# Expert mixture: gathers ordered ahead of scatters, residual rows moved into the norm; a spectral product and operand splits placed in the experts' blocks

## What was changed

In the mixture's loop GpSimd issues the gathers of tile j + 3 before the scatters of tile j. The first four 128-row pieces of the residual, and the spare rows, are made while VectorE works on the norm's reciprocal, go into the work buffers and are stored from there; the other stores wait until the first tile's rows have been gathered. Eight of the 32 place matrices are made on GpSimd in place of VectorE. The spectral product and the split before the chosen expert, and the split and the zeroing before the two-of-eight stage, move into the experts' own blocks, tile by tile, ahead of their loops; the experts' weight transfers and weight splits are in the same block on other engines.

```diff
@@ -719,23 +719,6 @@
                         does[what](*which)
 
 
-def split(c, tag, src, hi, lo):
-
-    nc = c.nc
-    rounded, rest = c.sem(f"{tag}_sp_rounded"), c.sem(f"{tag}_sp_rest")
-    with nc.Block() as block:
-        @block.scalar
-        def _(act):
-            for k in range(KD):
-                nc.scalar.activation(hi[:, k, :], src[:, k, :], ACT.Copy).then_inc(rounded, 1)
-
-        @block.vector
-        def _(dve):
-            for k in range(KD):
-                dve.wait_ge(rounded, k + 1)
-                nc.vector.tensor_tensor(lo[:, k, :], src[:, k, :], hi[:, k, :].bitcast(F32), ALU.subtract).then_inc(rest, 1)
-
...
@@ -777,11 +760,11 @@
         with nc.Block() as block:
             @block.sync
             def _(sp):
+                lead.sync(sp)
+
                 def body(r):
                     for s in range(2):
                         unit = source(sp, r, s)
-                        if load_extra:
-                            load_extra(sp, r, s, unit, q)
                         for p in range(3):
                             n = 3 * s + p
                             sp.wait_ge(q["raw_free"], r * 6 + n + 1)
...
@@ -810,6 +793,7 @@
 
             @block.tensor
             def _(pe):
+                lead.tensor(pe)
                 pe.sem_inc(q["unit_done"], 2)
 
                 def body(r):
@@ -820,6 +804,8 @@
                     def up(n):
                         s, i, m = steps[n]
                         t0 = tiles[s][i]
+                        if m == 0:
+                            pe.wait_ge(lead.split, KD * (t0 // TT + 1))
                         if n >= 2:
                             pe.wait_ge(q["prod"], r * SB + n + 1)
                         for p in range(2):
@@ -856,6 +842,7 @@
 
             @block.scalar
             def _(act):
+                lead.scalar(act)
                 act.sem_inc(q["down"], RING)
 
                 def body(r):
...
                             last = finish(dve, r, s, o, t0, c.bank[2 * (tile % 2) + o][:, :], q)
-                        if last is dve:
-                            dve.sem_inc(q["y_done"], 1)
-                        else:
-                            last.then_inc(q["y_done"], 1)
-                        if load_extra and (tile + 1) % len(tiles[0]) == 0:
-                            dve.wait_ge(q["y_done"], 2 + r * TB + tile + 1)
-                            dve.sem_inc(q["extra_free"], 1)
+                        last.then_inc(q["y_done"], 1)
 
                     for n in range(SB):
@@ -932,19 +911,43 @@
                 rolled(dve, body)
 
 
+class Cleared:
+
+
+    def __init__(self, c, hi, lo):
+        self.c, self.nc, self.hi, self.lo = c, c.nc, hi, lo
+        self.zeroed, self.rounded, self.split = (c.sem(f"m2_{n}") for n in ("zeroed", "rounded", "split"))
+
+    def sync(self, sp):
+        pass
+
+    def tensor(self, pe):
+        pass
+
+    def scalar(self, act):
+        for t in range(NT):
+            for k in range(KD):
+                tile = slice(t * TT, (t + 1) * TT)
+                self.nc.scalar.activation(self.hi[:, k, tile], self.c.x[:, k, tile], ACT.Copy).then_inc(self.rounded, 1)
+
+    def vector(self, dve):
+        for t in range(NT):
+            for k in range(KD):
+                tile = slice(t * TT, (t + 1) * TT)
+                dve.wait_ge(self.rounded, t * KD + k + 1)
+                self.nc.vector.tensor_tensor(self.lo[:, k, tile], self.c.x[:, k, tile], self.hi[:, k, tile].bitcast(F32),
+                                             ALU.subtract).then_inc(self.split, 1)
+        for k in range(KD):
+            self.nc.vector.memset(self.c.h[:, k, :], 0.0).then_inc(self.zeroed, 1)
+        dve.wait_ge(self.zeroed, KD)
+
+
 def two_of_eight(c, A):
 
     nc = c.nc
-    zeroed = c.sem("m2_zeroed")
     with ExitStack() as ctx:
         x_hi = c.sb("m2_x_hi", [P, KD, N], F32R, ctx=ctx)
         x_lo = c.sb("m2_x_lo", [P, KD, N], F32R, ctx=ctx)
-        split(c, "m2", c.x, x_hi, x_lo)
-        with nc.Block() as block:
-            @block.vector
-            def _(dve):
-                for k in range(KD):
-                    nc.vector.memset(c.h[:, k, :], 0.0).then_inc(zeroed, 1)
 
         def source(sp, r, s):
 
...
-            @block.tensor
-            def _(pe):
-                for t in range(NT):
-                    for o in range(KD):
-                        n = t * KD + o
-                        if n >= 4:
-                            pe.wait_ge(added, n - 3)
-                        for k in range(KD):
-                            last = nc.tensor.matmul(c.quad[n % 4], freq_mat[:, k, o * P:(o + 1) * P],
-                                                    c.h[:, k, t * TT:(t + 1) * TT], start=k == 0, stop=k == KD - 1)
-                        last.then_inc(mm, 1)
-
-            @block.vector
-            def _(dve):
-                dve.wait_ge(loaded, 16)
-                for t in range(NT):
-                    for o in range(KD):
-                        n = t * KD + o
-                        dve.wait_ge(mm, n + 1)
-                        x = c.x[:, o, t * TT:(t + 1) * TT]
-                        nc.vector.scalar_tensor_tensor(out=x, in0=c.quad[n % 4], scalar=bias[:, o:o + 1], in1=x,
-                                                       op0=ALU.add, op1=ALU.add).then_inc(added, 1)
+        gated_mlp(c, "m2", 8, 3, tiles, source, ACT.Gelu_apprx_tanh, x_hi, x_lo, Cleared(c, x_hi, x_lo), finish=finish)
+
+
+class Spectral:
+
+
+    def __init__(self, c, A, freq_mat, hi, lo, offset):
+        self.c, self.nc, self.A, self.freq_mat, self.hi, self.lo, self.offset = c, c.nc, A, freq_mat, hi, lo, offset
+        names = ("loaded", "mm", "added", "rounded", "split")
+        self.loaded, self.mm, self.added, self.rounded, self.split = (c.sem(f"sp_{n}") for n in names)
+
+    def sync(self, sp):
+        sp.dma_start(self.offset[:, :], self.A["L0_ffn_bias"]).then_inc(self.loaded, 16)
+
+    def tensor(self, pe):
+        for t in range(NT):
+            for o in range(KD):
+                n = t * KD + o
+                if n >= 4:
+                    pe.wait_ge(self.added, n - 3)
+                for k in range(KD):
+                    last = self.nc.tensor.matmul(self.c.bank[n % 4], self.freq_mat[:, k, o * P:(o + 1) * P],
+                                                 self.c.h[:, k, t * TT:(t + 1) * TT], start=k == 0, stop=k == KD - 1)
+                last.then_inc(self.mm, 1)
+        pe.wait_ge(self.added, NT * KD)
+
+    def scalar(self, act):
+        for t in range(NT):
+            for k in range(KD):
+                tile = slice(t * TT, (t + 1) * TT)
+                act.wait_ge(self.added, t * KD + k + 1)
+                self.nc.scalar.activation(self.hi[:, k, tile], self.c.x[:, k, tile], ACT.Copy).then_inc(self.rounded, 1)
+
+    def vector(self, dve):
+        dve.wait_ge(self.loaded, 16)
+
+        def rest(t):
+            for k in range(KD):
+                tile = slice(t * TT, (t + 1) * TT)
+                dve.wait_ge(self.rounded, t * KD + k + 1)
+                self.nc.vector.tensor_tensor(self.lo[:, k, tile], self.c.x[:, k, tile], self.hi[:, k, tile].bitcast(F32),
+                                             ALU.subtract).then_inc(self.split, 1)
+
+        for t in range(NT):
+            for o in range(KD):
+                n = t * KD + o
+                dve.wait_ge(self.mm, n + 1)
+                x = self.c.x[:, o, t * TT:(t + 1) * TT]
+                self.nc.vector.scalar_tensor_tensor(out=x, in0=self.c.bank[n % 4], scalar=self.offset[:, o:o + 1], in1=x,
+                                                    op0=ALU.add, op1=ALU.add).then_inc(self.added, 1)
+            if t:
+                rest(t - 1)
+        rest(NT - 1)
 
 
 TG = 4
 GT = T // TG
 
 
...
-        gated_mlp(c, "m1", HB, 1, tiles, source, ACT.Silu, x_hi, x_lo, c.h, bias=bias, finish=finish)
+        gated_mlp(c, "m1", HB, 1, tiles, source, ACT.Silu, x_hi, x_lo, Spectral(c, A, freq_mat, x_hi, x_lo, offset),
+                  bias=bias, finish=finish)
 
 
 H = 32
@@ -1955,6 +1975,7 @@
 ROWS_OUT = N + 2 * P
 ROUND = float(3 << 22)
 DEPTH = 3
+MINE = 24
 ROW = D + 2 * CHOICES
 C_LANE, C_NEW, C_TOKEN = 0, P, P + E * BLOCKS
 C_SPARE, C_RANK = C_TOKEN + BLOCKS, C_TOKEN + BLOCKS + LANES
@@ -2018,6 +2039,7 @@
         def place(b):
             return places[b // 24][:, b % 24, :]
         x_rows = cen[:, :, :, :].rearrange("p t k n -> p (t k n)").rearrange("p (t d) -> p t d", d=D)
+        x_first = work[:, 0:2, :].rearrange("p a (t d) -> p (a t) d", d=D)
         lane = const[:, C_LANE:C_LANE + P]
         fresh = const[:, C_NEW:C_NEW + E * BLOCKS]
         token = const[:, C_TOKEN:C_TOKEN + BLOCKS]
@@ -2048,19 +2070,23 @@
                         sp.dma_start(raw[:, j % 2, p * PART:(p + 1) * PART], A["L1_ffn_experts"][e, p, :, :])\
                             .then_inc(raw_in[j % 2][p], 16)
 
+                sp.wait_ge(s["x_ev"], 2)
```

(93 more changed lines are left out.)

## The program it belongs to

```python
# layer 0, after attention
def _L0_cond2_ref(...):            # two of eight gated MLPs per batch row, plus a shared one
    out, _ = jax.lax.scan(step, jnp.zeros_like(x), (skill_gate, skill_up, skill_down, dense_w.T))
    return out + _gemma_mlp(x, shared_gate, shared_up, shared_down)
def _L0_ffn_ref(x, w_freq_real, w_freq_imag, bias):
    x_freq = jnp.fft.fft(x, axis=-1)
    y_freq = jnp.einsum('bnd,do->bno', x_freq, w)
    return jnp.real(jnp.fft.ifft(y_freq, axis=-1)) + bias
x = x + _L0_ffn_ref(_L0_cond2_ref(x, ...), ...)
# layer 1 begins: one expert per batch row
out = (silu(x @ wu + bu) * (x @ wg + bg)) @ wd + bd
...
# the last step
def moe_ff(x, gate_w, w1, w2, w3):
    scores = xf @ gate_w
    topk_scores, topk_idx = jax.lax.top_k(scores, TOPK)      # TOPK = 2 of 8
    topk_probs = jax.nn.softmax(topk_scores, axis=-1)
    ...
    h = jax.nn.silu(jnp.einsum('td,edh->eth', xf, w1)) * jnp.einsum('td,edh->eth', xf, w2)
    out_e = jnp.einsum('eth,ehd->etd', h, w3)
    return jnp.einsum('etd,te->td', out_e, weight)
h = layernorm(x, ln2_scale, ln2_shift)
x = x + moe_ff(h, gate_w, w1, w2, w3)
```

## The kernel as it stood

| | us |
|---|---|
| median of 3 executions | 2554.84 |
| lowest, highest | 2551.22, 2556.3 |
| profiled execution, its own time | 2552.16 |
| its span | 2550.1 |
| PE (TensorE) busy | 2071.1 (81%) |
| DVE (VectorE) busy | 1598.5 (63%) |
| ACT (ScalarE) busy | 854.1 (33%) |
| POOL (GpSimd) busy | 424.3 (17%) |

### Profiler output for the unedited kernel

How to read it: one execution, slowest core, us unless ns; L and a number is a source line. 1 busy time by engine, 2 the same in 40 slices (tenths; PEclk the granted TensorE clock), 3 DMA queues, 4 the chain that set the end, 5 groups by cost and what they waited for, 6 DMA issues and landing times. The chain is left out here.

```text
span 2550.1 us, 32208 instructions
## 1 busy us (share of the span) xinstructions
PE 2071.1 (81%) x11288; PEld 1420.5 (56%) x11288; DVE 1598.5 (63%) x3510; ACT 854.1 (33%) x1587; POOL 424.3 (17%) x316
## 2 busy tenths in 40 slices
PE   7899998599999977767663856566999998977776
PEld 4466664488888754434332423323566653977776
DVE  4676771445453335799999999945667752644453
ACT  2255553223232222511211111122455552544443
POOL 0010110623240030001111000100101110143343
PEclk9799999799999988888877988787899999888888
DMA  4111110311010011000000000001111100655553
GB/s 151 44 34 45 33 35 1 116 46 61 25 49 0 0 50 73 9 9 1 9 9 17 9 9 0 0 17 43 42 45 33 46 16 5 193 147 150 133 147 65
DMA packets 52448, 122.19 MB, mean 48 GB/s; under 512 B 14224, under 2 KB 25232, under 8 KB 49488
## 3 DMA queue, kind: packets, MB, share of 16 engines
q1 hardware_dynamic: 42704, 107.40, 14.0%
q0 software_dynamic: 8832, 12.16, 2.9%
q10 hardware_dynamic: 768, 0.79, 0.1%
HBM read 84.09 MB, written 10.52 MB: 37 GB/s over the span
## 5 line engine op out<-in xcount | busy, mean ns | idle before, releaser
L672 DVE CUSTOM_DVE_ANT_0 a_junk<-pair,a_mask 128x512 f32<-128x512 f32 (+3 forms) x768 | 394.3, 551 | 187.7 <-PE pair L519 184.1
L633 ACT ACTIVATE a_prob<-pair 128x512 f32<-128x512 f32 (+3 forms) x768 | 328.9, 496 | 306.4 <-PE pair L543 303.2
L543 PE MATMUL pair<-a_qx,a_kx 98*128 98x512 f32 (+3 forms) x768 | 265.8, 393 | 6.6 <-ACT a_prob L633 6.4
L519 PE MATMUL pair<-a_kx,a_qx 96*128 96x512 f32 (+3 forms) x768 | 246.7, 392 | 22.0 <-DMA a_qx<-a_comp 17.9
L741 PE MATMUL pair<-m_x_hi,m_w_lo 128*128 128x512 f32 x448 | 179.1, 400 | 49.2 <-POOL m_w_lo L805 47.2
L924 DVE TENSOR_TENSOR m_h<-pair,m_g 128x512 f32<-128x512 f32 x96 | 66.4, 691 | 221.4 <-PE pair L743 220.2
L1265 PE MATMUL pair<-h_stream,r_w_kz 128*128 128x512 f32 x192 | 103.5, 692 | 118.9 <-DVE r_region L1671 113.4
L475 POOL TENSOR_SCALAR_AFFINE_SELECT a_prob<-a_prob 128x512 f32<-128x512 f32 x128 | 81.2, 634 | 699.3 <-ACT a_prob L633 699.3
L519 PEld LDWEIGHTS pair<-a_kx,a_qx 96*128 96x128 f32 x768 | 150.8, 204 | 69.9 <-DVE a_mx_raw L672 28.1
L543 PEld LDWEIGHTS pair<-a_qx,a_kx 98*128 98x128 f32 x768 | 143.2, 193 | 74.3 <-ACT a_prob L633 38.7
L742 PE MATMUL pair<-m_x_hi,m_w_hi 128*128 128x512 f32 x448 | 177.7, 397 | 0.0
(11 more groups left out here) (302 smaller groups left out, 4233.4 us busy)
## 6 DMA issues: line engine op xcount, KB each, us to landing
mx_raw<-in_L_ffn_experts SPq DMA_DIRECT2D x69, 512.0 KB, 4.3
m_raw<-in_L_cond_experts SPq DMA_DIRECT2D x18, 1024.0 KB, 4.8
a_kx<-a_comp SPq DMA_DIRECT2D x96, 128.0 KB, 2.4
a_qx<-a_comp SPq DMA_DIRECT2D x360, 32.0 KB, 2.0
r_w_ring<-in_r_q_w SPq DMA_DIRECT2D x8, 512.0 KB, 3.9
m_raw<-in_L_cond_experts SPq DMA_DIRECT2D x6, 512.0 KB, 3.3
token_rows<-mx_h_rows SPq DMA_DIRECT2D x2, 1040.0 KB, 7.3
x_stream<-in_x SPq DMA_DIRECT2D x1, 2048.0 KB, 11.3
```

The costliest lines, as they stand in the source:

```text
L519: nc.tensor.matmul(first_bank[t % FR][:, 0:c1 - c0], qx[0:PRODUCT, m % 2, a, i * P:(i + 1) * P], kx[0:PRODUCT, m % 3, a // 2, c0:c1], star ...
L543: nc.tensor.matmul(score_bank[t % SR][:, q0:TT], kx[0:ROWS, n % 3, a // 2, j * P:(j + 1) * P], qx[0:ROWS, n % 2, a, h * TT + q0:(h + 1) * ...
L633: nc.scalar.activation(prob[:, i % RING, a, q0:TT], score_bank[t % SR][:, q0:TT], ACT.Exp, scale=SCALE).then_inc(s["b_exp"], 1)
L672: nc.vector.tensor_tensor_reduce(out=junk[:, t % 2, 0:cols], in0=first_bank[t % FR][:, 0:cols], in1=mask[:, m0:m0 + cols], scale=1.0, scal ...
```

## Forecast, written ahead of the run

The mixture's loop was taken to be bound by TensorE waiting for gathered rows, not by any engine's work. Gains of 94 + 16 + 9 + 3 = 122 us led from 2554.8 to 2433 us, between 2405 and 2470 us.

## On the chip

The edit saved 5.6% of the run time.

The changed kernel takes 2410.02 us (2407.33 to 2414.42) against 2554.15 us (2551.22 to 2556.3), four executions each: 0.9438 of the time, 95% interval 0.942 to 0.9456, or 144 us less. The forecast of 2433 us lies 23 us too high; the way, the range and the ranking of the terms held.

A forecast was written before the change was run, and what follows sets the result against it.

The forecast's parts named there:

- TensorE's wait for gathered rows: Mixture's loop: TensorE stands still 3.99 us a tile until the gather lands; gathers issued ahead of the scatters should remove it.
- The loop's new length: Mixture's loop: 10.2 us a tile in place of 14.9, a gain of 4.7 us in each of 20 tiles, 94 us.
- The fear of stretched landings: Mixture's loop: transfers need 8.1 us a tile and fit closely, and the scatters' and gathers' landings will stretch.
- the slow case: Mixture: GpSimd holds scatters back, transfers saturate near 0.80, loop stays at 15 us; with slower place matrices and crowded norm, 2562 us.
- The share of the clock: Mixture's loop: TensorE's own 11.1 us a tile at granted clock 0.84 becomes 9.8 us at the first tiles' 0.95.
- The chosen expert: Chosen expert: x split, weight loads and split run under the spectral product; 15 us go, plus 1 us of clock.
- The two-of-eight stage: Two-of-eight stage: only the split, about 6 us, and some of the zeroing go, an estimate of 9 us.
- The mixture's head: Head of the mixture: eight place matrices on another engine and a shorter residual, against a possible broadcast delay, give 3 us.

## Review

### Why the prediction was right, and where its sizes were off

The main cause is the mixture's loop. Its gathers of token rows were issued behind the two scatters of the tile three before, and with three row slots that closed a cycle: turn of a tile's rows (a transpose on TensorE) and the down product of the tile before, scaled result, two scatters and two gathers issued by GpSimd, landing, next turn. In one tile before the change these took 3.47, 0.75, 6.4 and 4.3 us, 14.9 us together, while TensorE had 9 us of work. The first two of them stand in the timeline of the kernel before:

```profile
2387.89 1.12 PE L2140 MATMUL pair<-ident,mx_x_in 128*128 128x128 f32 x4 [3.99 <-DMA mx_x_in<-token_rows,mx_row_in]
...
2391.36 0.84 ACT L2262 ACTIVATE mx_y<-pair,mx_share 128x256 f32<-128x256 f32 x2 [6.01 <-PE pair L743]
...
2392.11 1.62 POOL L2301 DMA_INDIRECT out_rows<-mx_y,mx_row_out  x1 [8.53 <-ACT mx_y L2262]
```

With the gathers issued first the tile takes 9.09 us. With the loop's order alone put back the kernel took 2532.9 us, 123 us more than the changed kernel's 2410.0; with the old order and four slots in place of three it took 2413.0.

Point by point:

- That TensorE's wait for gathered rows bounds the loop, and that gathers placed ahead of the scatters remove it, was right: the wait is gone, and it comes back with the order.
- The loop's new length was the term that was mis-sized: 10.2 us a tile forecast, 9.09 measured, so 94 us forecast for the loop and 116 measured by the traces. The forecast took TensorE's busy time, 11.1 us a tile at a clock of 0.84, scaled it to the clock of the first tiles, 0.95, which gives 9.8 us, and added 0.4 us for slower landings. Of the 1.1 us that it was too long, 0.5 is the clock, which rose to 1.00 in the loop (11.1 x 0.84 is 9.3 us), and 0.4 the allowance, as TensorE was busy in 171.76 of 172 us. About 0.2 us are left; one tail a tile would be as long, since matmuls overlap in the profile (0.28 us each, one started every 0.117 us) and busy time counts the rest of the last one before each wait. A count comes closer: 72 products at 0.117 us and one turn of 0.6 us are 9.0 us.
- The fear of stretched landings was half right. Until the last tiles, scatters in the chain now land 5.4 to 7.3 us after their issue (the median of all is 6.0 us, against 3.8 with the loop's order put back), and a tile's two scatters wait for the two before, so this chain alone holds a tile at about 9.1 us: with 8 of a tile's 72 products left out (a third of the down projection) the kernel took 2412.8 us, no less. It just fitted. That the scatters of one tile must follow those of the tile before is what the Trainium skill states in "DMA: Bandwidth & Descriptors", Rules for kernel authors: an accumulating DMA reads its destination and writes it later, and another write that lands in between is lost, so one waits for the earlier one's semaphore. No run here overlapped the scatters of two tiles.
- The price of the slow case, 2562 us with the loop still at 15 us a tile, does not follow from the forecast's own terms: with the 16 and 9 us of the expert stages kept it would be about 2532 us, and the 30 us left for slower place matrices and a crowded norm were taken from no row; the mixture's head became 3 us shorter. With the loop's order alone put back, at 15.21 us a tile, the kernel took 2532.9 us.
- The share of the clock was in the forecast only as a ratio of levels. With the idle time filled by products that nothing uses, in the old order, the tile fell from 15.21 to 13.52 us at a granted clock of 1.00. So at least 1.7 us of the 6.1 us between 15.21 and 9.09 come from the low clock, on the turn and products behind the wait; TensorE still waited for rows, and the whole went only when these were there in time. The filling itself puts a floor of 12.8 us under that tile, so how the rest parts is not shown. "TensorE: Matmul & The Clock Gate" in the Trainium skill, What's actually happening, has two levels, 1.2 GHz after idle time and 2.4 GHz when busy; the traces agree, with a turn of 1.12 us behind a wait and 0.60 us without one.
- The chosen expert was forecast at 15 + 1 us (1 us for the clock) and gave 11.8: the first expert product came 12.1 us sooner after the start of the spectral product, and nothing was won behind it. The step that failed is that all of the weights' preparation would run under the spectral product. Their loads did; their split on GpSimd waited for a signal that TensorE sends behind that product. With the signal sent first, the first expert product came 2.7 us sooner, and VectorE's subtractions then were slower; the kernel took 2409.0 us, not told apart from 2410.0.
- The two-of-eight stage was forecast at 9 us and gave 11.1; the split and the zeroing both went from the path, and what is left in front of the first product is the load and split of its weights.
- The mixture's head was forecast at 3 us and gave 3.2, though with spectral product and splits in blocks of their own the same head gave 6.4 (58.3 us against 64.7). With those blocks put back the kernel took 2427.7 us, 17.6 more than the changed one, while the two stages lost 23.6; 6.0 us of their gain are given back in code that is the same. In the head this goes with a granted clock of 0.70 against 0.78. Why it falls there is open. So the 3 us came out right by luck: the mixture's own changes to its head gave about 6, and the moved blocks cost 3 there.

The prices by runs: the order 123 us, the blocks 17.6 us, and 144.1 - 122.9 - 17.6 = 3.6 us for the rest. By ratios to the kernel before, measured beside each run, they are 120, 15 and 9 us, so the split is good to some 5 us. No run parts the rest into the earlier residual rows, the later stores and the place matrices on GpSimd.

### What to carry to other kernels

Where an in-order queue issues both a tile's outputs and a later tile's inputs, add up the cycle that it closes (compute, result, issues, landing) and compare it with the work of a tile; either issue the inputs first or give them one slot more, which here came to the same within 3 us. Take an engine's work in a stretch from the pitch of its instructions at full clock, times their count, rather than from busy time that mixes two clocks and has waits in it. When work is moved into a block to run beside other work, follow each signal that the other engines wait for: one sent behind the moved work gives part of the overlap away.

### What was not expected of the hardware

- Subtractions of 128x512 with both inputs in SBUF took 1.28 us for two on VectorE while GpSimd stood still and 3.08 us for two beside GpSimd's copies and subtractions. The Trainium skill's "SBUF — State Buffer", Who interferes with whom, states that a VectorE instruction with two SBUF inputs contends with a GpSimd instruction that reads SBUF; these rows agree.
- Eight place matrices of 128x128 took GpSimd 8.24 us, 1.03 us each, beside VectorE, which made 24 in 6.56 us, 0.27 us each; GpSimd ended with them at 2178.9 us, VectorE at 2178.6.
- A stage whose code is the same can differ by 3 us between two kernels along with the granted clock, as the mixture's head did: 61.5 us, with 0.70 in its second quarter, against 58.3 us and 0.78.
